# First feed-forward: the end of the second rounding and the residual's factor on GpSimd

### Which function is being tuned?

```python
def act_quant(x, bits=8):
    qb = float(2 ** (bits - 1))
    scale = qb / jnp.clip(jnp.max(jnp.abs(x), axis=-1, keepdims=True), 1e-05)
    xq = jnp.clip(jnp.round(x * scale), -qb, qb - 1) / scale
    return x + jax.lax.stop_gradient(xq - x)
def h_bitlinear(x, w):                       # fwht: normalised Hadamard transform over 1024 features
    return jnp.einsum('bsh,oh->bso', act_quant(fwht(x)), weight_quant(w))
...
    gate = bitlinear(x, w_gate)
    up = bitlinear(x, w_up)
    intermediate = jax.nn.silu(gate) * up
    return h_bitlinear(intermediate, w_down)
...
x = x + jnp.tanh(g_ffn[0]) * _L0_ffn_ref(_layernorm(x, axis=-1), L0_ffn_w_gate, L0_ffn_w_up, L0_ffn_w_down)
```

### Which lines change?

The factor's product (the last line of `z_scale`) and `z_int` leave VectorE. GpSimd runs both for each tile: it waits for the rounded tile, and from the third tile on for the turn of the tile two before it, multiplies the factor, waits for its own result, and then does the subtraction and the cap. The operations and the semaphore counts stay the same.

```diff
                 e.tensor_scalar(zs, zs, f0k[:, 2, i:i + 1], None, ALU.mult).then_inc(f0_zs, 1)
-                dve_step(e, e.tensor_scalar(zm, zm, f0c[:, 9:10], None, ALU.mult))
-
-            def z_int(i):
-                e.wait_ge(f0_rd, i + 1)
-                if i >= 2:
-                    e.wait_ge(f0_ztp, i - 1)
-                e.tensor_scalar(f0zq[:, i % 2, :], f0z32[:, i % 2, :], -ROUND, 127.0, ALU.add, ALU.min).then_inc(f0_z, 1)
...
-                if f0_tile(n, 1) is not None:
-                    z_int(n - 1)
...
         def f0_pool(e):
+            for i in range(NT):
+                zm = f0m[:, 16 + i:17 + i]
+                e.wait_ge(f0_rd, i + 1)
+                if i >= 2:
+                    e.wait_ge(f0_ztp, i - 1)
+                pool_step(e, e.tensor_scalar(zm, zm, f0c[:, 9:10], None, ALU.mult))
+                e.tensor_scalar(f0zq[:, i % 2, :], f0z32[:, i % 2, :], -ROUND, 127.0, ALU.add, ALU.min).then_inc(f0_z, 1)
+            e.wait_ge(f0_z, NT)
             finish(e, 3)
```

### What does the profiler show before the change?

One profiled execution on the slowest core, in us unless ns is written; L12 is line 12 of the kernel. 1 busy time (PEld: TensorE's weight loads), 2 busy tenths in 40 slices (PEclk: granted clock), 3 DMA queues, 4 the chain that ended last, 5 costly groups with the idle time before them and its releaser, 6 DMA issues.

```text
span 1338.1 us, 22678 instructions
## 1 busy us (share of the span) xinstructions
PE 1141.0 (85%) x8080; PEld 842.0 (63%) x8103; DVE 853.2 (64%) x1926; ACT 609.3 (46%) x1389; POOL 337.3 (25%) x312
## 2 busy tenths in 40 slices
PE   4866869899855998899999988999289999999894
PEld 3554644454432665788988855777267888888753
DVE  7669966777754683356555666544667866666565
ACT  5564545566641423344343243222337755555352
POOL 0040012122112002122122126777202322223032
PEclk9656987999957999989999979999589999999997
DMA  7000025000033115200000092533520000000100
GB/s 251 3 22 21 0 94 237 1 2 1 1 113 105 67 68 200 65 1 1 1 1 1 0 348 69 196 104 103 172 102 1 1 1 1 1 1 1 44 5 32
DMA packets 41226, 81.68 MB, mean 61 GB/s; under 512 B 6752, under 2 KB 30176, under 8 KB 39328
## 3 DMA queue, kind: packets, MB, share of 16 engines
q1 hardware_dynamic: 35840, 65.84, 13.6%
q0 software_dynamic: 5280, 14.42, 3.3%
HBM read 65.31 MB, written 16.91 MB: 61 GB/s over the span
## 4 chain that ended last, share of the span: by engine, by line
PE 66%; DVE 19%; issue 4%; ACT 4%; DMA 3%; POOL 2%; SPq 1%; DVEq 0%; ACTq 0%; POOLq 0%
PE psum L2912 4%; PE psum L2058 4%; PE psum L2950 4%; PE psum L2464 4%; PE psum L2030 4%; PE psum L2922 4%; PE psum L2484 3%; PE psum L1622 2%; PE psum L1255 2%; PE psum L2894 2%; PE psum L2874 2%; PE psum L1983 2%; PE psum L3251 2%; PE psum L1961 2%; PE psum L1230 2%
## 5 line engine op out<-in xcount | busy, mean ns | idle before, releaser
L1316 ACT ACTIVATE c_probs<-psum 128x512 f32<-128x512 f32 x128 | 75.2, 603 | 47.4 <-PE psum L1241 47.4
L1415 DVE TENSOR_REDUCE c_max<-psum 128x2 f32<-128x512 f32 x128 | 81.5, 678 | 21.6 <-PE psum L1230 20.5
L2950 PE MATMUL psum<-a_wo,a_outT 128*128 128x256 f32 x256 | 75.1, 405 | 0.7 <-DVE x_tok L3134 0.7
L2058 PE MATMUL psum<-a_wo,a_outT 128*128 128x256 f32 x256 | 75.2, 407 | 0.0
L3017 ACT ACTIVATE a_probs<-psum,a_max,a_q_rstd 128x128 f32<-128x128 f32 x128 | 56.8, 457 | 18.2 <-DVE a_max L3079 18.2
L2464 PE MATMUL psum<-m_experts,m_tileT 128*128 x188 | 63.6, 461 | 1.7 <-DVE m_tileT L2692 1.7
L2112 ACT ACTIVATE a_probs<-a_probs,a_max 128x64 f32<-128x64 f32 x128 | 42.7, 334 | 44.9 <-DVE a_max L2168 44.9
L2030 PE MATMUL psum<-ctxT_yT_hi,a_wq 128*128 128x128 f32 x256 | 53.5, 293 | 8.2 <-DVE a_qT L2154 7.1
L2154 DVE TENSOR_TENSOR a_qT<-psum,a_columns 128x512 f32<-128x512 f32 x32 | 22.0, 688 | 58.1 <-PE psum L2030 58.1
L1622 PE MATMUL psum<-m_w,m_tileT 128*128 x120 | 54.3, 595 | 2.4 <-DVE m_tileT L1811 2.4
L2094 ACT ACTIVATE a_q_squares<-a_qT 128x512 f32<-128x512 f32 x32 | 20.1, 628 | 77.7 <-DVE a_qT L2154 77.3
(11 more groups left out here) (554 smaller groups left out, 3369.5 us busy)
## 6 DMA issues: line engine op xcount, KB each, us to landing
m_w<-m_w SPq DMA_DIRECT2D x8, 1536.0 KB, 14.4
m_experts<-m_e SPq DMA_DIRECT2D x16, 608.0 KB, 13.0
a_wq<-a_wq SPq DMA_DIRECT2D x2, 2048.0 KB, 11.2
a_wo<-a_wo SPq DMA_DIRECT2D x2, 2048.0 KB, 12.0
m_rows_back<-m_back SPq DMA_DIRECT2D x4, 1024.0 KB, 8.9
ctxT_yT_hi<-f_gate_up SPq DMA_DIRECT2D x2, 1024.0 KB, 7.3
a_sin_cos<-a_trig SPq DMA_DIRECT2D x1, 2048.0 KB, 9.8
m_rows<-m_zeros SPq DMA_DIRECT2D x1, 1920.0 KB, 11.3
```

The lines of the kernel that those rows point to most:

```text
L1316: e.activation(c1P[:, n % 8, :, :], ps[:, 2 + n % 2, :].rearrange("p (k t) -> p k t", k=2), ACT.Exp, scale=float(1.0 / np.sqrt(np.float32( ...
L1415: e.tensor_reduce(c1M[:, u % 2, j, :], ps[:, c1_score_bank(n), :].rearrange("p (q t) -> p q t", q=2), AX.X, ALU.max).then_inc(c1_mx, 1)
L2058: ins = e.matmul(ps[:, 7, 0:D], a2at[:, i % 2, h, :, :], a2wo[:, h, :], start=(h == 0 and g is None), stop=(h == HQ - 1), skip_group_check ...
L2950: ins = e.matmul(ps[:, 7, 0:D], a3at[:, i % 2, h, :, :], a3wo[:, h, :], start=(h == 0 and g is None), stop=(h == HQ - 1), skip_group_check ...
```

### How fast was the old version?

| what | before |
|---|---|
| median of 3 runs | 1336.5 us (1330.44 to 1337.98) |
| profiled execution, its own time | 1339.88 us |
| span of its profile | 1338.1 us |
| mean granted TensorE clock | 0.898 of full speed |
| TensorE busy, share of the span | 85% |
| VectorE busy | 64% |
| ScalarE busy | 46% |
| GpSimd busy | 25% |
| VectorE L1010 (`z_int`), x8 | 5.5 us busy, mean 687 ns |
| VectorE L1004 (the factor), x8 | 1.6 us busy, mean 204 ns |

### Did it help?

New time over old: 1.0057, so slower.

The changed kernel takes 1346.1 us (median of 36 runs, 1337.0 to 1353.8) against 1337.6 for the kernel before in the same series. The ratio is 1.0057, with a 95% interval of 1.0041 to 1.0073, so it is 7.6 us slower (5.5 to 9.8). The ratio is that of the means of all fast runs of either kernel; the medians lie 8.5 us apart. The forecast was 1334.5 us.

The account below looks back on a forecast made before the run. In the first feed-forward VectorE and the engine ring bound by turns; about 0.7 us per tile pair over three to four pairs, nothing at the end, gave 2 to 3 us: 1334.5 us, 2 below before, range 1329.5 to 1340.

Parts of the forecast that it names:

- 1.6 us for 1024 columns and 0.3 for the factor: GpSimd's time per tile in the first feed-forward: 1.6 us estimated for the conversion, 0.3 for the factor ahead of it.
- It stays hidden, with 1 us to spare: Between a tile's rounding and TensorE's turn: 2.9 us of room for GpSimd's 1.9, so its delivery delays nothing.
- 2 to 3 us from VectorE: Gain in the tile loop from work taken off VectorE: about 0.7 us per pair of tiles, three to four pairs.
- ScalarE and TensorE set the pace: First tile of each pair: Hadamard product takes 3.68 us, VectorE waits 0.36 for the SiLU; removing the factor buys nothing.
- its own 0.2 us on VectorE: Factor's product, 0.20 us per tile before the SiLU-bound multiplication: gains nothing in a pair's first tile, about 0.15 in the second.
- I count nothing at the end: End of the stage: the last tile's longer path over GpSimd eats what VectorE gives back, so 0 us counted.
- The way to the other side that was named: GpSimd needs some 4 us, TensorE's turn waits over 1 in eight tiles, about 9 in all: 1345 us; 0.09 for over 0.5% slower.

### Why was the prediction wrong?

**What happened, and the main cause.** The forecast was 1334.5 us, 2 us faster. The kernel became 7.6 us slower (ratio 1.0057, interval 1.0041 to 1.0073). The main cause is that in the last tile GpSimd delivers the rounded integers 4.1 us after the rounding's end where VectorE delivered them after 0.8: 0.31 us for the factor, 0.1 until the conversion starts, 3.64 us for the conversion (VectorE: 0.69). The last tile has nothing to hide that behind. From the last rounding to the end of the stage it takes 10.01 us instead of 6.67, and with this one tile back on VectorE 6.65 us again, at 1340.6 us for the kernel. While tiles are in flight, the same path and GpSimd's hold on VectorE cancel all that VectorE was given: the stretch from the first rounding to the last, called the loop below, takes 58.02 us against 57.69. Both together, 68.03 against 64.36 us, make 3.7 us (3.9 in a second trace of the changed kernel, and 1 us more against the shorter loop of 56.67 us that the same code took in another trace).

**"1.6 us for 1024 columns and 0.3 for the factor" missed.** This is the time that GpSimd was given for one tile. It was scaled from a bare conversion of 256 columns (396 ns), and it is the step that failed; the two terms below it, "hidden" and "nothing at the end", hang on it. The factor did take 0.31 us. The conversion took 3.64 us, 2.3 times the estimate: here a subtraction followed by a minimum, with conversion on output, was not four times a bare cast. The Trainium skill, GPSIMD Engine Reference, § 4.1 Engine selection, calls one-input elementwise work on GpSimd "roughly line-rate"; the trace disagrees, since VectorE does this very instruction in 0.68 us, a fifth of GpSimd's time.

**"It stays hidden, with 1 us to spare" missed.** This was GpSimd's delivery in the middle of the stage. There were 2.9 us between the rounding's end and TensorE's turn, and 4.1 were needed. TensorE waited 12.9 us in front of the eight turns instead of 1.1. Most of this is not lost time: with only the lateness added to the kernel before (a GpSimd task of 4.0 to 4.5 us that hardly touches memory), the loop grew by 1.3 us, of which 0.55 lie in its five middle tiles (from the second rounding to the seventh), and the end of the stage by 3.9.

**"2 to 3 us from VectorE" was right about VectorE's work and wrong about what is left of it.** The prediction had GpSimd held up by VectorE as a possibility, and not VectorE by GpSimd. After GpSimd's start one butterfly instruction per tile takes 1.32 or 1.52 us instead of 0.68. That is 0.64 or 0.84 us per tile, against 0.7 that left VectorE (its tile, without waits and holds, takes 8.12 us before and 7.4 in the changed kernel): on average nothing is left. With the same GpSimd instruction run on a buffer of its own in the kernel before, for which nobody waits, one butterfly took 1.13 us and five tiles took 42.83 us instead of 41.46: this is GpSimd's doing. The Trainium skill, SBUF — State Buffer, § SBUF: two separate sides, has GpSimd and a VectorE instruction with two SBUF inputs excluding each other on a shared port pair for the whole instruction. The trace agrees that such instructions are held, and disagrees on how long: 0.4 to 0.8 us of GpSimd's 3.6 to 4.1, while the butterflies behind the held one ran in 0.68 to 0.69 us alongside it.

**"ScalarE and TensorE set the pace" in every other tile, with a Hadamard product of 3.68 us, rested on a low clock.** The same sixteen products took 2.05 us in the next tile, and 1.6 us earlier the SiLU would not have kept VectorE waiting for 0.36 us (an estimate). In the changed kernel the granted clock from 128 to 186 us was 1.00 instead of 0.88 and the product took 2.05 us in every tile of that stretch, but the conversion came late instead and VectorE waited 0.41 us for the SiLU where it had waited 0.36. So the loop did not gain from the faster clock either. Why the clock was higher there is not shown.

**The factor was judged by its own 0.2 us on VectorE, and not by where it goes.** In front of GpSimd's conversion it delays everything behind by 0.4 us. With the factor back on VectorE and the conversion left on GpSimd, the loop takes 55.80 us, 1.9 below the kernel before and 2.2 below the changed one (five tiles: 39.97 us against 41.46 and 41.89), and the kernel 1341.1 us (ratio 1.0010, 0.9981 to 1.0038, which is not told from the kernel before). So in this one trace the loop gains 1.5 to 2 us when the factor stays away, and the 2.9 us that the end of the stage still loses outweigh it. Taking the factor alone off GpSimd gives back 2.6 us of the stage, nearly as much as taking the last tile off it (3.2 us): the factor's place is a second cause beside the last tile.

**"I count nothing at the end" missed by 3.3 us.** This was the last tile's way over GpSimd after the loop, and the largest single miss. Before, the last product had 1.3 us of slack behind VectorE's layer-norm statistics. With GpSimd's time at the predicted 1.9 us the turn would have come 1.1 us late (an estimate: 1.9 less the 0.8 of before), within that slack, so it was the size of GpSimd's time that broke this term. TensorE's clock then used up the slack: the granted clock was 0.59 between 186 and 188 us and 0.50 (1.2 GHz) from 188 to 196, where before had 1.00 from 186 to 190, and the last turn and product took 1.03 and 1.89 us instead of 0.62 and 1.05. Without it about 2 of the 3.3 us would be left (an estimate: 3.34 less the 1.30 of slack). The low clock alone cost nothing: with GpSimd converting a buffer of its own, for which nobody waits, the last turn took 1.03 us too and the end of the stage 6.68. The clock fell before most of TensorE's wait of 3.69 us for the conversion, and it also fell, to 0.60, in a kernel with nothing late up to there, so no run shows that the wait lowered it.

**The way to the other side that was named** had a GpSimd instruction near 4 us and gave 1345 us. The condition came true (3.64 us) and the time nearly so, but not by the sum given for it, over 1 us in each of eight tiles; that the two times agree is luck. The steady tiles lose under 0.1 us each (8.37 against 8.28), and the last tile pays.

**Open.** The stage accounts for 3.7 to 3.9 us (up to 4.9 against the shortest loop of the same code), the timed runs show 5.5 to 9.8. Delaying the stage's end alone, by 4.2 us, cost 5.6 us (2.5 to 8.6), which settles neither that the delay is merely passed on nor that it is paid twice. The 220-odd us right behind the stage took 221.6 to 222.7 us in the four traces where GpSimd ran no conversion in the last tile, and 224.5 to 227.4 in the four where it did, at a slightly lower granted clock (0.80 to 0.81 against 0.82 to 0.83). Two of those four kernels were slower than before by only 1.3 and 3.1 us in the timed runs, so this is a hint and no cause. Where the rest arises was not found.

### What carries over to other kernels?

Work given to an engine off the path is hidden only while the pipeline is full: sum the path of the last tile separately, and add there what a slower clock makes of the instructions that follow. Take the duration of an instruction on another engine from a row with the same operation and arguments, or allow for a factor of two (it was 2.3 here), and see whether the deadline still holds. Do not put a small instruction in front of a large one on the new engine only because both left the old one: here 0.4 us in front turned a loop of 55.8 us into one of 58.0. Compare stretches of a loop only with the granted clock beside them: the same code took 56.7 us in one trace and 57.7 in another.

### What did the runs show of the hardware that was not expected?

- The subtraction with minimum from float32 to bfloat16, 128x1024, takes 3.62 to 3.65 us on GpSimd where it starts ahead of VectorE's first butterfly or with none about, and 3.92 to 4.17 where a butterfly already runs, against 0.68 us on VectorE. On a buffer of its own, started beside VectorE's own subtraction, it took 4.03 to 4.13 us.
- GpSimd holds a VectorE butterfly near its own start only. Where the conversion starts first, the held one ends 1.58 us after its start (155.40 to 156.98, and 162.74 to 164.32 with the factor back on VectorE); where a butterfly already runs, the one behind it is held and ends 1.95 us after (147.06 to 149.01). The next ones run at full speed although the conversion goes on for 2 us more. A GpSimd power over 23 columns, just as long, holds nothing.
- The same GpSimd power of 128x23 took 4.01 us in some tiles and 4.51 in others.
